# Block scales a word apart, three PSUM pairs for gate and up, and a shifted slot plan in the first feed-forward stage

**Trace summary.** One profiled execution on the slowest core, in us unless ns is written; L12 is line 12 of the kernel. 1 busy time (PEld: TensorE's weight loads), 2 busy tenths in 40 slices (PEclk: granted clock), 3 DMA queues, 4 the chain that ended last, 5 costly groups with the idle time before them and its releaser, 6 DMA issues.

```text
span 1584.0 us, 26585 instructions; the slowest of 8 cores (1572.9 to 1584.0 us)
## 1 busy us (share of the span) xinstructions
PE 1368.3 (86%) x8800; PEld 753.6 (48%) x8800; DVE 1118.9 (71%) x1518; ACT 796.8 (50%) x1013; POOL 348.1 (22%) x365
## 2 busy tenths in 40 slices
PE   0455778999996999997999999957999999999996
PEld 0232333555553454455666666633545545455553
DVE  7975774888765999935666777645776776777762
ACT  5683553888753665534555555433434433433431
POOL 5541221655531323301122222110000000000000
PEclk9977998999998999998999999979999999999998
DMA  7459695687852589823233321183001001001000
GB/s 196 152 158 213 150 155 168 189 251 231 279 193 78 163 264 321 274 79 140 91 118 117 149 96 45 51 289 124 27 28 54 28 28 50 31 27 41 28 14 27
DMA packets 53574, 202.50 MB, mean 128 GB/s; under 512 B 6144, under 2 KB 8448, under 8 KB 48448
## 3 DMA queue, kind: packets, MB, share of 16 engines
q1 hardware_dynamic: 52896, 192.15, 36.1%
q0 software_dynamic: 544, 8.65, 4.9%
HBM read 143.89 MB, written 73.92 MB: 138 GB/s over the span
## 4 chain that ended last, share of the span: by engine, by line
PE 63%; DVE 19%; issue 7%; DMA 6%; ACT 3%; DVEq 1%; POOL 1%; SPq 1%; ACTq 0%; POOLq 0%
PE psd L635 10%; PE psg L614 9%; PE psu L614 9%; PE psg L546 6%; PE psP L702 6%; PE psu L546 6%; DMA s_h<-hc 4%; PE psd L570 4%; PE psP L723 4%; DVE bmh L1261 2%; DVE hq L1279 2%; PE psT L520 2%; DVE wbm L1261 2%; PE psT L590 2%; DVE wq L1279 2%
## 5 line engine op out<-in xcount | busy, mean ns | idle before, releaser
L1616 POOL TENSOR_TENSOR wl<-wl,wiv 128x1024 f32<-128x1024 f32 (+1 forms) x68 | 174.5, 2566 | 182.2 <-DVE wiv L1267 182.2
L546 PE MATMUL psg<-Wcg,xqT 128*128 128x512 bf16 (+1 forms) x768 | 183.3, 385 | 31.8 <-DVE hc L1326 29.5
L614 PE MATMUL psg<-Wg,xqT 128*128 128x512 bf16 (+1 forms) x768 | 168.9, 363 | 4.1 <-DVE hA L1429 2.7
L546 PE MATMUL psu<-Wcu,xqT 128*128 128x512 bf16 (+1 forms) x768 | 171.8, 367 | 0.0
L614 PE MATMUL psu<-Wu,xqT 128*128 128x512 bf16 (+1 forms) x768 | 168.4, 362 | 0.0
L570 PE MATMUL psd<-Wd,hqT 128*128 128x512 bf16 x704 | 160.5, 385 | 0.0
L635 PE MATMUL psd<-Wd,hqT 128*128 128x512 bf16 x704 | 156.9, 383 | 1.4 <-ACT hqT L1087 1.4
L546 PEld LDWEIGHTS psg<-Wcg,xqT 128*128 128x128 bf16 x768 | 75.8, 103 | 106.8 <-issue 48.4
L520 PE MATMUL psT<-ident,wq 128*128 128x128 bf16 x528 | 47.6, 242 | 88.6 <-DVE wq L1279 62.3
L1326 DVE TENSOR_TENSOR hc<-sg,psu 128x512 f32<-128x512 f32 x96 | 60.2, 636 | 80.6 <-PE psu L546 34.0
L546 PEld LDWEIGHTS psu<-Wcu,xqT 128*128 128x128 bf16 x768 | 76.8, 100 | 82.1 <-issue 8.5
(11 more groups left out here) (138 smaller groups left out, 2556.9 us busy)
## 6 DMA issues: line engine op xcount, KB each, us to landing
hin<-s_h SPq DMA_DIRECT2D x16, 1408.0 KB, 9.0
s_h<-hc SPq DMA_DIRECT2D x80, 256.0 KB, 4.8
xin<-x SPq DMA_DIRECT2D x32, 512.0 KB, 8.1
wl<-wgate SPq DMA_DIRECT2D x22, 512.0 KB, 4.4
wl<-wup SPq DMA_DIRECT2D x22, 512.0 KB, 4.4
wl<-wdown SPq DMA_DIRECT2D x16, 512.0 KB, 4.9
s_x<-xin SPq DMA_DIRECT2D x16, 512.0 KB, 7.1
xl<-s_x SPq DMA_DIRECT2D x16, 512.0 KB, 7.3
```

Source lines behind the costliest of these rows:

```text
L546: m = t.matmul(ps[n % 2][:, 0:mw], xqT0[i][:, kk * 128:(kk + 1) * 128], Wc[w][c % 3][:, kk * mw:(kk + 1) * mw], start=(kk == 0), stop=(kk ...
L614: m = t.matmul(ps[n % 2][:, 0:mw], xT[:, kk * 128:(kk + 1) * 128], z["W" + w][:, DK * m0 + kk * mw:DK * m0 + (kk + 1) * mw], start=(kk == ...
L1616: done(g.tensor_tensor(wb(x), wb(x), over16(iv, nb), ALU.mult), scaled or name + "_scaled", *key)
```

**Timings so far.**

| what | value |
|---|---|
| median of 3 runs | 1582.0 us (1579.48 to 1589.29) |
| the profiled execution's own time | 1585.54 us |
| its span on the slowest core (core 6) | 1584.0 us |
| spans of the 8 cores | 1572.9 to 1584.0 us |
| granted PE clock, mean of a core | 0.952 to 0.964 |
| PE busy | 1368.3 us (86%) |
| DVE busy | 1118.9 us (71%) |
| ACT busy | 796.8 us (50%) |
| POOL busy | 348.1 us (22%) |

**Reference program.**

```python
def fp4_quant_dequant(x):                       # blocks of 16 along the last axis
    xb = x.reshape(shape[:-1] + (shape[-1] // 16, 16))
    scale = jnp.max(jnp.abs(xb), axis=-1, keepdims=True) / 6.0
    scale = jnp.maximum(scale, 1e-12)
    idx = jnp.searchsorted(_MID, jnp.abs(xb / scale))
    return (_GRID[idx] * jnp.sign(xb) * scale).reshape(shape)

def ffn(x):                                     # I = 2816
    gate = fp4_linear(x, w_gate); y = fp4_linear(x, w_up)
    return fp4_linear(jax.nn.silu(gate) * y, w_down)

x = x + 0.5 * ffn(layernorm(x))
x = x + attention(layernorm(x))
x = x + 0.5 * ffn(layernorm(x))
```

**Modification.**

- The scales of the weights' and of x's blocks lie in every second 4-byte word, where they lay in every one.
- Gate and up of the first feed-forward have three PSUM banks each in place of two, and the PE begins a unit once the h of the unit three before it has been made.
- The weight pieces of slots 8 to 35 come one slot later, in slots that hold no x tile.
- The layernorm statistics of x (on DVE) and their root (on POOL) come one slot earlier, from x's slot 10 on.
- ACT's roundings of the weight pieces of slot 3 (the fourth) are done in slot 4.

```diff
+XSTAT = {s - (t >= 4): t for s, t in XSTEP.items()}
...
     if s < 36:
-        return 19 + (s - 8) // 4 + 1
+        return 19 + (s - 5) // 4
...
 def rounds_in(s):
-    return pieces_in(s) if s < LEAD else range(0) if s == LEAD else pieces_in(s - 1)
+    return pieces_in(s) if s < LEAD - 1 else range(0) if s < LEAD else pieces_in(s - 1)
...
-    wsh = [A(f"wsh{i}", 64, F32) for i in range(3)]
+    apart = lambda ap: ap.rearrange("p (b t) -> p b t", t=2)[:, :, 0]
+    wsh = [apart(A(f"wsh{i}", 128, F32)[:]) for i in range(3)]
...
-    shx0 = [A(f"shx0_{i}", 64, F32) for i in range(2)]
+    shx0 = [apart(A(f"shx0_{i}", 128, F32)[:]) for i in range(2)]
...
+    pst.close()
+    psg0 = [PS(f"psg0_{i}", 512, F32) for i in range(3)]
+    psu0 = [PS(f"psu0_{i}", 512, F32) for i in range(3)]
...
-                if n >= 2:
-                    t.wait_ge(*at("h_made0", n - 2))
-                for w, ps, name in (("g", psg, "gate0"), ("u", psu, "gu0")):
+                if n >= 3:
+                    t.wait_ge(*at("h_made0", n - 3))
+                for w, ps, name in (("g", psg0, "gate0"), ("u", psu0, "gu0")):
                     for kk in range(DK):
-                        m = t.matmul(ps[n % 2][:, 0:mw], xqT0[i][:, kk * 128:(kk + 1) * 128],
+                        m = t.matmul(ps[n % 3][:, 0:mw], xqT0[i][:, kk * 128:(kk + 1) * 128],
...
-                done(s.activation(sg0[n % 2][:, 0:mw], psg[n % 2][:, 0:mw], AF.Silu),
+                done(s.activation(sg0[n % 2][:, 0:mw], psg0[n % 3][:, 0:mw], AF.Silu),
...
-                                 psu[n % 2][:, 0:mw], ALU.mult), "h_made0", n)
+                                 psu0[n % 3][:, 0:mw], ALU.mult), "h_made0", n)
...
         for s in range(SLOTS):
+            if XSTAT.get(s, NT) + 2 < NT:
+                statistics(XSTAT[s] + 2)
             if s in XSTEP:
                 t = XSTEP[s]
-                if t + 2 < NT:
-                    statistics(t + 2)
...
-            if s in XSTEP:
-                t = XSTEP[s]
+            if s in XSTAT:
+                t = XSTAT[s]
                 if t + 2 < NT:
                     i = t + 2
                     g.wait_ge(*at("x_var0", i))
```

**After the run.** Change in run time: -0.83%.

The changed kernel took 1569.66 us (median of 8 runs) against 1583.64 us for the kernel before on the same chips: ratio 0.9917, 95% interval 0.9893 to 0.9941. Medians count every run; ratios leave out the runs in which the cores of a die ran slower at a lower granted clock. The profiled execution has a span of 1568.5 us on its slowest core (core 1), and cores between 1552.4 and 1568.5 us.

A forecast was written before the change was run, and what follows sets the result against it. Between 160 and 215 us it took a chain through DVE's weight-piece work and the PE as the limit, after 245 us the PE alone. 9 + 3.3 + 1, about 13 of 1582 us, gave 1569 us, between 1551 and 1584.

The forecast's parts named there:

- The 9 us of the rounds: Up part, 160 to 215 us: weight piece's DVE work leaves the chain, 3 us off each of three rounds.
- The 3.3 us of the spaced scales: DVE's scale instruction, before 98 us: eight long ones become short if the spacing works, 8 x 0.41, or 3.3 us.
- The roundings, counted as nothing: ACT's roundings of weight pieces, moved by a slot: no effect on the time.
- The 1 us of later waits on h: The PE's waits on h later on: about 1 us gained.
- The stores, said to be untouched: Store of h holding up everything for 31.3 us, and a second at 215 us: length unchanged, they only begin earlier.
- the rival: Faster units meet attention-weight copies a third time; a store holds DVE about 30 us: 1599 us (over 1% slower: 0.08).

**Why the time came out as predicted, and which terms did not.**

**The main cause.** The kernel got faster by 13.4 us at the last h of the up part (497.7 to 484.3 us), in total by the ratio 0.9917, mainly because the new slot plan keeps TensorE at its full clock while x tiles and weight pieces are quantised. Before, the PE waited 1.44 us for the x tile and, 0.61 us later, 2.55 us for the weight piece; then its clock fell to 1.2 GHz, and the next 8 matmuls took 3.27 us where others take 1.89. With the pieces in slots of their own the waits are 1.45, 1.26 and 1.09 us with units between them, the granted clock there stays at 1.00, and a round of four slots takes 19.43 us, not 21.19. The PE's idle time between the 9th and the 33rd h is the same, 18.1 and 18.2 us; the time at half clock fell from 21.7 to 9.3 us, and the part of it in which the PE was busy from 18.9 to 5.7 us. Half of that, about 6.6 us of the 11.6 us by which the stretch shrank in the mean, is the clock's by estimate; the rest is that the PE was 1.7 units further at the 9th h, in which the third PSUM pair has a share.

Two kernels show the cause. With three PSUM pairs but the old slots for pieces and statistics, the time was that of the kernel before (ratio 0.9994). And in a kernel with the old slots and the old two pairs, in which the PE merely ran 6 useless matmuls in its gap, rounds shrank to 19.51 us and the stretch, without waits for stores of h, from 112.7 to 104.3 us (both with one copy of an attention weight started a slot later). That kernel as a whole gained little (1585.28 us, ratio 0.9976), because longer waits for stores, 12.9 us in the mean, not 7.9, took most of it back. The Trainium skill, TensorE: Matmul & The Clock Gate, section "HAM oscillation — how this bites in real kernels", tells of a kernel whose wait for a DMA throttles the PE back, so that its next tile starts cold. The 3.27 us behind the two waits agree with the cold start; here the waits were two, for DVE, and each shorter than the page's.

**The 9 us of the rounds: the right sum by the wrong step.** The prediction took the weight piece's DVE work off the path, 3 us a round in three rounds, and put the room at 3.9 us. The step that failed is that the wait for the piece is the price: the PE still waits 3.80 us a round, 3.99 before, and what a round saved is 1.76 us, nearly all of it the clock. Three or four rounds a core had such a slow start, about 5 to 7 us. That the stretch still got 9.3 us shorter in the medians is due to the 1.7 units that the PE was further when it began, for which the prediction had no term. That the sum of the two is close to 9 is luck.

**The 3.3 us of the spaced scales: nothing.** The instruction takes 0.25 to 0.26 us in the mean on every core before and after, and 8 to 10 of a core's 68 take over 0.5 us, as before, the longest 0.94. All of these run while POOL multiplies, but so do 6 to 9 of the short ones; why some get long is open. With the scales side by side again the kernel took 1567.84 us (ratio 0.9922). The Trainium skill, VectorE: DVE Perf Modes, section "What auto-detection actually checks", ties the two-port mode to a single source and a destination in SBUF and to their outermost dimensions, and names no spacing of words for it; by that the spacing shouldn't alter the instruction, and the equal means agree.

**The roundings, counted as nothing: 3.1 us lost.** DVE waits longer for the 10th piece, and the 7th h comes at 127.5 us, not 124.4. With that move undone it came at 124.2 us, and the kernel took 1566.55 us (ratio 0.9906, an interval that overlaps with the changed kernel's).

**The 1 us of later waits on h: 3.7 us.** The third PSUM pair pays at the very end of the up part, where DVE and ACT also prepare the first h tiles of the down part: from the 89th to the last h 15.9 us, and 19.4 us with two pairs, a kernel that took 1574.53 us (ratio 0.9946). The prediction had the mechanism right and its size too small. What shortened the way from the 33rd to the 89th h by 1.2 us is open.

**The stores, said to be untouched, and the rival.** The prediction said that the change leaves the stores alone; its rival was a third long wait for a store when units come faster, about 30 us in price. It is real but smaller, and the change escapes it only because it moved the statistics too. With the pieces moved and the statistics left, the kernel took 1588.27 us (ratio 1.0022): the fourth copy of an attention weight started 22 us behind the third, not 27 to 30, and on six cores its packets followed the third's within 1.8 us, so that a store of h issued late in the third landed only behind the fourth, and DVE was held up for 10.0 to 12.5 us. With that copy started one slot later, still with the old statistics, it took 1574.75 us (ratio 0.9927). In the kernel before, the later copy alone changed nothing (ratio 1.0010). The way from the 7th to the 9th h, with the wait for the first long store, also got 2.3 us shorter, 22.3 us for 24.6. That goes with the slot plan: it took 25.0 us with the old slots for pieces and statistics, 23.1 us with the old statistics alone, and 21.5 to 21.9 us with the third pair, the spacing or the moved roundings undone.

So +3.1 - 2.3 - 9.3 - 1.2 - 3.7 = -13.4 us, next to a forecast sum of 13: the total was right by luck. The 3.3 us of the scales did not come, the end gave 2.7 us more than its 1 us, and the 3.1 us lost in the head were won back elsewhere, 2.3 and 1.2 us.

**What to carry to other kernels.**

Where an engine in order waits twice close together, look at the speed of what runs next, not only at the length of the waits: with the same idle time cut into shorter waits and work between them, a round took 1.76 us less here. Moving one step of a pipeline also moves whatever is issued behind it in program order; here the weight pieces, moved without the statistics, brought two background copies within 2 us of each other on most cores, and the whole gain was gone (ratio 1.0022). A buffer ring hides a slow transfer only as long as the ring lasts: four h buffers cover about one round, 19 to 21 us, so stores that took 18 to 22 us cost little and those near 30 us cost about 10.

**What the runs showed of the hardware.**

- A PE that does useless matmuls can be the faster one: 6 matmuls of 512 columns (1.46 us) in a gap took 1.7 us off a round of 21.2 us (of the round; the kernel as a whole took 0.9976 of the time before).
- Behind waits of 1.44 and 2.55 us, 0.61 us apart, the granted clock fell to half; with waits of up to 1.45 us and units between them it did not.
- A store of 256 KB of h, 5.3 us from issue to landing in the median, took 15 to 22 us in the changed kernel when it was issued in the first 6 us of an HBM-to-HBM copy, whose packets run for 17 to 22 us: it landed 0.8 to 3.1 us behind the copy's last packet.
- With the pieces moved and the statistics left, a store issued 15 to 17 us into one copy took 28.1 to 30.2 us where the next copy's packets followed within 1.8 us, and 7.4 to 7.9 us where 2.9 or 4.0 us lay between the copies. In the kernel before, the store of 29.29 us lay across two copies 1.5 us apart.
- The first slow store took 28.77 and 31.30 us with only the first copy beside it, so the copies aren't all of it; on core 6 of the kernel before it landed 12 us behind that copy's last packet. What share of the DMA engines each transfer takes was not measured.
